# Flamingo block: a reordered front of the alignment and two unused TensorE products

### What does this kernel compute?

```python
def _pairwise_euclidean(a, b):
    ...
    return jnp.sqrt(jnp.maximum(aa + bb - 2.0 * ab, 0.0))
def _align_one(small, large):              # small: 77 context rows, large: 512 normalised tokens
    D = _pairwise_euclidean(small, large)
    R = _dtw_cost(D)      # r[i,j] = D[i,j] + min(up, left, diagonal)
    i_idx, j_idx, valid = _backtrack(R, T_small, T_large)
    contrib = small[i_idx] * valid[:, None].astype(small.dtype)
    return jnp.zeros((T_large, d), dtype=small.dtype).at[j_idx].add(contrib)
...
x = x + jnp.tanh(g_xattn[0]) * _L0_xattn_ref(ctx_1024, _layernorm(x, axis=-1))   # vmap of _align_one
x = x + jnp.tanh(g_ffn[0]) * _L0_ffn_ref(_layernorm(x, axis=-1), ...)            # 64 experts of 64, 8 chosen, 1 shared
x = x + jnp.tanh(g_xattn[1]) * _L1_xattn_ref(_layernorm(x, axis=-1), ctx_1024, ctx_1024, ...)   # 16 heads over 77 keys
x = x + jnp.tanh(g_ffn[1]) * _L1_ffn_ref(_layernorm(x, axis=-1), ...)            # 8 experts of 344, 2 chosen, 1 shared
return x
```

### Which lines change?

- The first stores of distances carry 24 rows instead of 16; the stores of the later rows start only when the first lanes have landed, and the blank values of scr_d are stored earlier in the queue.
- The context is loaded in four transfers (32 and 7 rows, and 32 and 6) instead of two.
- ScalarE takes the root of batches 0 and 1 ahead of the last copies of turned tokens.
- Two products of 128x512, whose result nobody reads, stand on TensorE behind the turn of the context and behind the lane tables (`keep_warm`).
- Prepared weights have four input buffers instead of two, their stores go through ScalarE's queue instead of GpSimd's, and `meet` stands behind groups 7 to 10.
- The first part of the path is stored and loaded at group 22, inside the loop over groups, and the loads of half 1 reverse the source instead of the target.

```diff
@@ -53,13 +53,14 @@
     PAD = COLS - S
     HALF = (KEYS + 1) // 2
     LOWER = KEYS - HALF
-    FIRST_ROWS, DIST_ROWS = 16, 40
+    FIRST_ROWS, DIST_ROWS = 24, 40
     KROWS = 64 + DIST_ROWS
     SLOTS = HALF + CH - 1
     MEET = HALF - 1
     FIRST_SLOT = [0, 64]
     LSLOT = 64 + SLOTS + 1
     MIRROR = 2 * 64 + LOWER - 1
+    CTX_PARTS = [(0, slice(0, 32)), (64, slice(HALF, HALF + 32)), (32, slice(32, HALF)), (96, slice(HALF + 32, KEYS))]
     LANE = LSLOT * CW
     ON_LANE = SLOTS * CW
     assert 2 * HALF - KEYS in (0, 1) and HALF <= DIST_ROWS and 16 * B == 64
@@ -91,7 +92,8 @@
     ROUTE1_BEFORE = {2: [(0, 0), (1, 0), (2, 1), (2, 2)], 3: [(2, 3)], 4: [(2, 4)], 5: [(2, 5)]}
     SPLIT_AT = 2
 
-    MEET_PARTS, VALUE_AT = {9: range(0, 4), 10: range(4, 8), 11: range(8, 12), 12: range(12, CH)}, 16
+    PATH_AT, PREP = 22, 4
+    MEET_PARTS, VALUE_AT = {7: range(0, 4), 8: range(4, 8), 9: range(8, 12), 10: range(12, CH)}, 16
     TURN3 = {5: 0, 7: 1}
     UP, DOWN, WIDE = P, 2 * P, 3 * P
 
@@ -181,7 +183,7 @@
         w_raw = sb("w_raw", [P, 2, WIDE])
         w_hi = sb("w_hi", [P, 2, WIDE], F32R)
         w_lo = sb("w_lo", [P, 2, WIDE], F32R)
-        prep_in = sb("prep_in", [P, 2, WIDE])
+        prep_in = sb("prep_in", [P, PREP, WIDE])
         prep_out = sb("prep_out", [P, 2, WIDE])
         router = [sb("router0", [P, E0]), sb("router1", [P, E1])]
         act_hi = sb("act_hi", [P, 2, 512], F32R)
@@ -332,7 +334,7 @@
         s_sel = sem("router_chosen_weights")
         s_wt = sem("router_weights_ready")
         s_mst = [sem(f"mask0_stored{b}") for b in range(B)] + [sem("mask1_stored")]
-        s_pin = [sem(f"prep_loaded{j}") for j in range(2)]
+        s_pin = [sem(f"prep_loaded{j}") for j in range(PREP)]
         s_pzero = sem("prep_zeroed")
         s_pt = sem("prep_transposed")
         s_pout = sem("prep_copied")
@@ -466,8 +468,8 @@
 
         def later_rows(engine, d):
 
-            engine.wait_ge(s_zero, 16 * -(-LSLOT // SLOTS))
             engine.wait_ge(s_dist, B)
+            engine.wait_ge(s_dld, 16 * 2 * B)
             for b in range(B):
                 store_dist(engine, d, b, FIRST_ROWS, DIST_ROWS, s_dst2[d])
 
@@ -495,19 +497,17 @@
 
             first, last = ON_PARTS[part][0], (HALF, LOWER)[d] if part == 0 else ON_PARTS[part][1]
             engine.wait_ge(s_onst[d], 16 * (part + 1))
-            at_slot, lane_step = (first, 1) if d == 0 else (SLOTS - last, -1)
-            row = first if d == 0 else 64 + LOWER - last
+            row, lane = (first, ON_LANE + CW) if d == 0 else (64 + LOWER - last, CW - ON_LANE)
+            at_cell = first * CW if d == 0 else (SLOTS - last) * CW - (CH - 1) * lane
             for b in range(B):
                 cells = pmask[row:row + last - first, b, PAD * (1 - d):PAD * (1 - d) + COLS].rearrange("i (c w) -> i c w", w=CW)
-                engine.dma_start(cells if d == 0 else cells[:, ::-1, :],
-                                 at(scr_on[d, b], at_slot * CW,
-                                    [[CW, last - first], [ON_LANE + lane_step * CW, CH], [1, CW]])).then_inc(s_path[d], 16)
+                engine.dma_start(cells, at(scr_on[d, b], at_cell, [[CW, last - first], [lane, CH], [1, CW]])).then_inc(s_path[d], 16)
 
         def load_prep(engine, g, r0, r1):
 
-            j = g % 2
-            if g >= 2:
-                engine.wait_ge(s_pt, g - 1)
+            j = g % PREP
+            if g >= PREP:
+                engine.wait_ge(s_pt, g - PREP + 1)
             if r1 - r0 < P:
                 engine.wait_ge(s_pzero, 1)
             for rows, m, src in prep_rows(r0, r1):
@@ -541,6 +541,11 @@
             sp.dma_start(router1_rows[:], r1_w).then_inc(s_rw[1], 16)
             sp.wait_ge(s_pool, 2)
             sp.dma_start(scr_one.rearrange("(p c) -> p c", c=P), ones[0:TOK // P, :]).then_inc(s_one, 16)
+            sp.wait_ge(s_blank, 1)
+            for first in range(0, LSLOT, SLOTS):
+                n = min(SLOTS, LSLOT - first)
+                sp.dma_start(scr_d[:, :, first:first + n].rearrange("b c s w -> (b c) (s w)"),
+                             dl[0:B * CH, 0:n].rearrange("p s w -> p (s w)")).then_inc(s_zero, 16)
             sp.dma_start(w_raw[:, 0, 0:I0], sg0).then_inc(FF_RAW[0][0], 16)
             sp.dma_start(w_raw[:, 0, UP:UP + I0], su0).then_inc(FF_RAW[0][0], 16)
             for k in range(2):
@@ -559,13 +564,8 @@
                     sp.dma_start(w_raw[I0 * k:I0 * (k + 1), j, DOWN:DOWN + P], src).then_inc(FF_RAW[0][j], 16)
 
             raw0(1, 1)
-            for g in range(2):
+            for g in range(PREP):
                 load_prep(sp, g, *prep_span(g))
-            sp.wait_ge(s_blank, 1)
-            for first in range(0, LSLOT, SLOTS):
-                n = min(SLOTS, LSLOT - first)
-                sp.dma_start(scr_d[:, :, first:first + n].rearrange("b c s w -> (b c) (s w)"),
-                             dl[0:B * CH, 0:n].rearrange("p s w -> p (s w)")).then_inc(s_zero, 16)
             sp.wait_ge(s_zero, 16 * -(-LSLOT // SLOTS))
             for b in range(B):
 
@@ -581,9 +581,12 @@
                 load_lanes(sp, d, B - 1, 0, FIRST_ROWS, s_dld)
             later_rows(sp, 0)
             later_lanes(sp, 0)
-            for g in range(2, GROUPS[1]):
+            for g in range(PREP, GROUPS[1]):
                 load_prep(sp, g, *prep_span(g))
-            for part in range(len(ON_PARTS)):
+                if g == PATH_AT:
+                    store_path(sp, 0, 0)
+                    load_path(sp, 0, 0)
+            for part in range(1, len(ON_PARTS)):
                 store_path(sp, part, 0)
                 load_path(sp, part, 0)
             sp.wait_ge(FF[0]["wlo"], 1)
@@ -751,21 +754,7 @@
             pool.wait_ge(s_lc, 1)
             nc.gpsimd.tensor_scalar(lane_columns[:], lane_columns[:], lane_table[:, BASE:BASE + 1], None, ALU.add).then_inc(s_pool, 1)
 
-            def prep_store(g):
-                pool.wait_ge(s_pout, g + 1)
-                pool.dma_start(scr_w1[g], prep_out[:, g % 2, :]).then_inc(s_pst[g % 2], 16)
-
-            for g in range(GROUPS[1]):
-                r0, r1 = prep_span(g)
-                if r1 - r0 < P:
-                    pool.wait_ge(s_pt, g - 1)
-                    nc.gpsimd.memset(prep_in[:, g % 2, :], 0.0).then_inc(s_pzero, 1)
-                if g == 1:
-                    attention_prep()
-                    lanes_laid(pool)
-                if g >= 1:
-                    prep_store(g - 1)
-            prep_store(GROUPS[1] - 1)
+            attention_prep()
 
             def attention():
                 pool.wait_ge(s_aw, 16 * 8)
@@ -877,7 +866,7 @@
                     root(k, b)
                     if k == 0 and b == 0:
                         context()
-                    if b >= 1:
+                    if b >= 1 and not (k == 0 and b == B - 1):
                         high(k, b - 1)
                     if k == 0 and b == 1:
                         lane_tables()
@@ -886,6 +875,8 @@
                 if k == 0:
                     act.wait_ge(s_lc, 1)
                     dist_root(0)
+                    high(0, B - 2)
+                    dist_root(1)
                 if k in (0, 2):
                     high(k, B - 1)
                 if k == 2:
@@ -893,13 +884,13 @@
                     query(B - 1)
 
             act.wait_ge(s_cz, 1)
-            for first, keys in ((0, slice(0, HALF)), (64, slice(HALF, KEYS))):
+            for first, keys in CTX_PARTS:
                 act.dma_start(ctx_sb[first:first + keys.stop - keys.start], ctx_1024[:, keys].rearrange("b k d -> k b d")).then_inc(s_ctx, 16)
             act.wait_ge(s_pool, 2)
             nc.scalar.activation(root_one[:], ones[:, 0:1], ACT.Sqrt)
             nc.scalar.activation(dl, ones[:, 0:CW].unsqueeze(1).broadcast_to([P, SLOTS, CW]), ACT.Copy, scale=0.0).then_inc(s_blank, 1)
             norm(0)
-            for b in range(1, B):
+            for b in range(2, B):
                 dist_root(b)
 
             act.wait_ge(s_gate, 32)
@@ -945,6 +936,11 @@
                 if g >= 2:
                     act.wait_ge(s_pst[g % 2], 16 * (g // 2))
                 nc.scalar.activation(prep_out[:, g % 2, :], ps[7][:, 0:WIDE], ACT.Copy).then_inc(s_pout, 1)
+                if g == GROUPS[1] - 1 - PREP:
+                    nc.scalar.activation(prep_in[:, g % PREP].rearrange("p (n c) -> p n c", c=P),
+                                         ones[:].unsqueeze(1).broadcast_to([P, 3, P]), ACT.Copy, scale=0.0).then_inc(s_pzero, 1)
+                act.wait_ge(s_pout, g + 1)
+                act.dma_start(scr_w1[g], prep_out[:, g % 2, :]).then_inc(s_pst[g % 2], 16)
                 if g == 0:
                     later_lanes(act, 1)
                 if g == 1:
@@ -962,9 +958,12 @@
                                          scale=minus_row[:, h:h + 1]).then_inc(s_hm, 1)
                 if VALUE_AT <= g < VALUE_AT + len(CHUNK_HEADS):
                     value_block(*CHUNK_HEADS[g - VALUE_AT])
```

(19 more changed lines are left out.)

### What did one profiled run look like?

How to read it: one execution, slowest core, us unless ns; L and a number is a source line. 1 busy time by engine, 2 the same in 40 slices (tenths; PEclk the granted TensorE clock), 3 DMA queues, 4 the chain that set the end, 5 groups by cost and what they waited for, 6 DMA issues and landing times.

```text
span 763.2 us, 13274 instructions
## 1 busy us (share of the span) xinstructions
PE 657.4 (86%) x3528; PEld 505.1 (66%) x3528; DVE 573.4 (75%) x1632; ACT 396.4 (52%) x706; POOL 354.0 (46%) x328
## 2 busy tenths in 40 slices
PE   4528530899999999999999869988989999999997
PEld 2215310778888888888888646655768888888885
DVE  6579795877777777777777785789867777777775
ACT  3733220355566556556556644445445555655554
POOL 4012120366666666666666560000256666666664
PEclk9755555589999999999999967999799999999999
DMA  5565453048677777767776200000157656665761
GB/s 147 59 109 153 146 161 63 0 100 180 133 156 155 145 146 157 154 131 156 160 141 148 59 2 1 3 2 12 38 100 161 154 139 155 154 148 133 162 152 56
DMA packets 83117, 86.50 MB, mean 113 GB/s; under 512 B 41078, under 2 KB 62063, under 8 KB 80135
## 3 DMA queue, kind: packets, MB, share of 16 engines
q1 hardware_dynamic: 76876, 79.67, 48.9%
q0 software_dynamic: 1600, 4.92, 1.7%
q10 hardware_dynamic: 4603, 1.47, 1.4%
HBM read 76.84 MB, written 9.17 MB: 113 GB/s over the span
## 4 chain that ended last, share of the span: by engine, by line
PE 71%; DVE 15%; DMA 4%; issue 3%; ACT 2%; POOL 1%; SPq 1%; ACTq 0%; DVEq 0%; POOLq 0%
PE bank L1189 7%; PE bank L1190 7%; PE bank_quad L1345 7%; PE bank L1191 7%; PE bank_pair L1189 7%; PE bank_quad L1342 7%; PE bank_pair L1190 7%; PE bank_pair L1191 7%; PE bank_quad L1343 7%; DVE arena L1665 2%; PE bank_pair L1238 2%; PE bank L1281 2%; DMA scr_d<-arena 2%; DVE rden L1795 1%; DMA prep_in<-in_L_ffn_wd 1%
## 5 line engine op out<-in xcount | busy, mean ns | idle before, releaser
L799 POOL TENSOR_TENSOR act_lo<-arena,act_hi 128x512 fp32r<-128x512 f32 x232 | 300.8, 1297 | 188.5 <-ACT act_hi L989 146.3
L1003 ACT ACTIVATE arena<-bank 128x512 f32<-128x512 f32 x232 | 139.2, 600 | 183.3 <-PE bank L1191 183.3
L1899 DVE TENSOR_TENSOR bank_pair<-arena,bank_pair 128x512 f32<-128x512 f32 x220 | 152.5, 693 | 100.3 <-ACT arena L1003 70.5
L1907 DVE TENSOR_TENSOR arena<-bank_pair,arena 128x512 f32<-128x512 f32 x220 | 152.1, 692 | 15.4 <-DMA arena<-scr_mask 3.2
L989 ACT ACTIVATE act_hi<-arena 128x512 fp32r<-128x512 f32 x232 | 144.3, 622 | 11.9 <-DVE arena L1897 7.5
L1345 PE MATMUL bank_quad<-act_lo,w_hi 128*128 128x512 f32 x232 | 92.9, 401 | 3.5 <-POOL act_lo L799 3.5
L1189 PE MATMUL bank_pair<-xn_hi,w_hi 128*128 128x512 f32 x232 | 93.0, 401 | 1.9 <-DVE arena L1897 1.1
L1189 PE MATMUL bank<-xn_hi,w_hi 128*128 128x512 f32 x232 | 93.1, 401 | 0.0
L1342 PE MATMUL bank_quad<-act_hi,w_hi 128*128 128x512 f32 x232 | 93.0, 401 | 0.0
L1190 PE MATMUL bank<-xn_hi,w_lo 128*128 128x512 f32 x232 | 93.0, 401 | 0.0
L1190 PE MATMUL bank_pair<-xn_hi,w_lo 128*128 128x512 f32 x232 | 92.3, 398 | 0.0
(11 more groups left out here) (252 smaller groups left out, 992.6 us busy)
## 6 DMA issues: line engine op xcount, KB each, us to landing
arena<-scr_mask SPq DMA_DIRECT2D x94, 512.0 KB, 6.2
scr_w<-prep_out POOLq DMA_DIRECT2D x25, 192.0 KB, 2.6
w_raw<-scr_w SPq DMA_DIRECT2D x25, 192.0 KB, 6.5
w_raw<-in_L_ffn_expert_gate_k SPq DMA_DIRECT2D x32, 64.0 KB, 5.8
w_raw<-in_L_ffn_expert_up_k SPq DMA_DIRECT2D x32, 64.0 KB, 5.6
w_raw<-in_L_ffn_expert_down_k SPq DMA_DIRECT2D x64, 32.0 KB, 5.2
prep_in<-in_L_ffn_wg SPq DMA_DIRECT2D x21, 64.0 KB, 1.9
prep_in<-in_L_ffn_wu SPq DMA_DIRECT2D x21, 64.0 KB, 2.0
```

The costliest lines, as they stand in the source:

```text
L799: nc.gpsimd.tensor_tensor(act_lo[:, k % 2, :], act_a[:, k % 2, :], act_hi[:, k % 2, :].bitcast(F32), ALU.subtract).then_inc(FF[f]["alo"], 1)
L1003: nc.scalar.activation(act_s[:, k % 2, :], ps[4 + k % 2][:], ACT.Silu).then_inc(FF[f]["silu"], 1)
L1899: nc.vector.tensor_tensor(ps[6 + i][:], act_s[:, i, :], ps[6 + i][:], ALU.mult).then_inc(FF[f]["t"], 1)
L1907: nc.vector.tensor_tensor(act_a[:, i, :], ps[6 + i][:], mask[:, j, 512 * k:512 * (k + 1)], ALU.mult).then_inc(FF[f]["act"], 1)
```

### How long did it take before?

| what | us |
|---|---|
| median of 3 runs (lowest, highest) | 768.05 (765.27, 769.39) |
| profiled execution: time, span | 764.94, 763.2 |
| TensorE, VectorE, ScalarE busy | 657.4, 573.4, 396.4 |
| context lands | 8.9 |
| wave of 53 slots (L1604 to L1612) | 43.4 to 77.8 |
| search for the meeting column (L1643) | 81.2 |
| copies of the last 12 weight groups (L947) | 84.3 to 110.0 |
| backward walk | 83.9 to 124.8 |
| aligned sum (L1183) | 132.8 |

### What did the forecast say?

Up to about 135 us the kernel was taken as a serial front, with the feed-forward parts untouched; four terms, 2.5 + 2.5 + 2.6 + 0.5 = 8.1 us won, gave 760.0 us, range 755.0 to 764.5 us.

### Faster or slower?

New time over old: 0.9953, so close to no change.

The changed kernel took 763.58 us (median of 20 runs, 761.56 to 767.76), and the kernel before, measured beside it, 767.24 us (765.0 to 774.03). The ratio is 0.9953, with a 95% interval of 0.9936 to 0.997: faster by 3.7 us, less than half of the 8.1 us that were forecast, and close to the upper end of the range (764.5 us).

What follows compares the result with a forecast made beforehand.

Steps and rivals of the forecast that it cites:

- The distances: First batch's distance products and roots: root taken in ScalarE's idle gap, unused products bring TensorE's faster rate; 2.5 us won.
- The way through device memory: Last distances' store to wave start: later rows wait for the first lanes, first stores grow to 24 rows; 2.5 us net.
- The meeting sums: VectorE's 3.35 us wait for meeting sums on TensorE: four buffers and sums two groups earlier leave 0.7 us; 2.6 us won.
- The path: Context rows and path loads without a reversed target: 0.5 us won.
- The rival: Remaining 14 weight groups end after the path is ready, delaying the aligned sum by 12 us, to 772 us; held unlikely.

### Why was the prediction wrong?

**The main cause.** Of the 8.1 us forecast, 3.7 us came. The rest was held back by work for the weight groups in the way of the front: loads of two further groups, which the change put ahead of the first distance stores on the sync engine's queue, and three groups between the sums of the meeting column on TensorE, which it left there when it moved the sums. With these loads moved behind the stores and all sums made in one place, and nothing else altered, the kernel took 757.92 us, a ratio of 0.989 to the kernel before (0.9862 to 0.9919); that is 8.4 us by the ratio and 7.5 us by the medians. With the loads alone moved it took 759.09 us (ratio 0.9922, 0.9896 to 0.9948), an interval that still overlaps a little with the changed kernel's.

**The distances: forecast 2.5 us, the trace shows 2.1.** The size came near, the reason held only in part, and some of it is luck. The root of batch 0 on ScalarE started at 17.75 us and not at 20.2, in the gap that the new order opened for it. The two unused products brought TensorE's faster rate into the products of batch 0, as forecast, and they cost nearly what was forecast, 1 us each: without them the first product of batch 0 started 1.8 us earlier, 0.3 us of it through an earlier context. What they won was no more than that. Without them the last distances were ready at 30.04 instead of 30.41 us and the kernel took 760.99 us (ratio 0.9939, against 0.9953 with them), so that they win nothing that can be measured. The context also landed 1.0 us earlier than before (7.9 against 8.9 us), which the forecast had in its smallest term. The luck: the six traced executions that have the two products and the same order of work on TensorE and ScalarE ended the last distances between 28.0 and 30.9 us, so that this term would read anything from 1.6 to 4.5 us against the one trace of the kernel before.

**The way through device memory: forecast 2.5 us won, 1.0 us lost. This is the step that failed most.** The time from the last distances to the wave was 10.9 us before and 11.9 us after. The traces give the three legs of it. From the end of the distances to the last of their stores the wait grew from 0.4 to 3.3 us; the store itself took 6.2 instead of 5.8 us; and from its landing to the wave it took 2.4 instead of 4.7 us, so that keeping the later rows away did win 2.3 us there. Beside the last store of the kernel before stood only ScalarE's half of the later rows; the sync engine's half was issued from 39.9 us on, in the leg that did win. Two things were missing in the sum.
- The first is the size of the stores. The prediction said in words that they grow by half, but charged too little. The last store of 24 rows took 6.20 us in the changed kernel and 4.9 to 5.5 us in four traces of other kernels with 24 rows, and 4.19 us with 16 rows and the later rows kept away; there the wave started 7.3 us after the last distances. That design was no way out, since slot 16 then waited 7.2 us and the kernel took 766.71 us (ratio 1.002). The rows are written in pieces of 35 values, 140 bytes; where the Trainium skill, "DMA: Bandwidth & Descriptors", section "Why small descriptors are slow (HBM only)", names fixed costs of each small packet, the trace agrees: between 32 and 38 us of the changed kernel the DMA engines were busy about 0.6 of the time and moved some 60 GB/s, while in the kernel before, from 44 to 78 us, they were busy 0.55 of the time and moved 146 GB/s.
- The second is the order of the queue, and it is the larger. Four buffers instead of two put the loads of groups 2 and 3 ahead of the first store. The distances of batch 0 were ready at 22.3 us and stored at 24.5 us, and each later step of the queue waits for a landing before it goes on. With the loads moved behind the stores the wave started at 39.67 instead of 42.27 us, 9.1 us after the last distances: 1.7 us less than before, so that 2.7 of the 3.5 us that the forecast missed here were this order. The prediction did not look at this queue at all. With the loads left ahead and the old transport of rows put back (16 rows, the later rows at once) the wave started 12.6 us after the last distances, so that the new transport by itself wins about 0.7 us.

**The meeting sums: forecast 2.6 us, the trace shows 0.3.** The prediction took the groups ahead of the sums to be what VectorE waited for, and two groups fewer to be the cure. The groups between the sums are what matters. Each of them costs TensorE 3.05 us with its four sums, three of them 9.2 us, while the wave needs about 7.7 us for the 11 slots in between (0.70 us each near its end); hence a wait that moving the sums does not remove. It was 1.28 us with the sums moved two groups further ahead, and none with all of them behind one group and the two loads moved. On top of that, the weight groups ran late in this execution: group 7, the first with sums, started at 67.89 us, against 64.75 us before. The later rows' store landed at 52.1 us, ScalarE copied group 1 only behind their lanes, at 54.3 us (44.4 us before), and the store of a prepared group then took 4.5 us. How much of this belongs to the design is open, since the kernel without the two unused products, with its sums at the same groups, started group 7 at 64.28 us and waited 1.35 us; by that trace the term would be 2.0 us and not 0.3.

**The path: forecast 0.5 us, the trace shows 0.9.** Loads with a forward target are issued in about 0.4 us each instead of 0.81 us, and three of them stand in a row on the chain, for 1.3 us; the last load then took 0.4 us longer to land.

**The rival.** That the groups behind the sums would end after the path and hold the aligned sum back did not come true: after the change TensorE took up group 24 at 116.3 us and the path ended at 130.5 us, and even with 16 groups behind the sums, and the two loads moved, the aligned sum started at 123.5 us.

The terms by the trace are 2.1 - 1.0 + 0.3 + 0.9 = 2.3 us at the aligned sum; the medians say 3.7 us, with an interval of 2.3 to 4.9 us. The difference of 1.4 us is not settled: the profiled execution after was 1.9 us above its median, and from the aligned sum to the end the profiled executions of the eight kernels differ by up to 4 us, in an order that none of the edits explains.

### What carries over to other kernels?

When a change gives a side stream more buffers, look where its extra loads land in the queue that also carries the critical stores: prefetches ahead of them cost both their issue time and, through waits for landings, every step behind. When results that follow a serial engine step by step are interleaved with other work, count the work between the first and the last of them, not the work ahead of the first. Moving part of a contended transfer away pays only as far as the part that stays doesn't grow with it: here it grew from 16 to 24 rows, and the move by itself was worth about 0.7 us.

### What did the hardware show that was not expected?

- The moment at which TensorE's faster rate comes differs much between executions. The granted clock of 10 to 19 us stood at 1.00 in the rows of the kernel before, the level of 2.4 GHz, and yet its products started 0.9 us apart until 18 us and 0.48 us apart afterwards. With the two unused products, TensorE was busy without a pause from about 8 us on. In the profiled execution of the changed kernel the turn of batch 1 still took 1.06 us, at 14.37 us; in that of the kernel with its sums at groups 5 to 8, which is the same up to there, it took 0.73 us at 12.65 us, and the last distances were ready 2.4 us earlier:

```profile
11.71 1.10 PE L1083 MATMUL bank<-ctx_sb,ident 128*128 128x512 f32 x2
12.65 0.73 PE L1104 MATMUL bank_quad<-ident,xn 128*128 128x128 f32 x4
13.31 0.64 PE L1125 MATMUL bank<-arena,ctxT_neg 128*64 128x512 f32 x1
```

  The Trainium skill, "TensorE: Matmul & The Clock Gate", section "Part 1: The HAM clock gate (the "warmup" mystery)", says that the slow state is the default and that activity releases it, and that the moment varies between runs. The rows agree with both, but the spread of 0.5 us either way that the section gives is too small for them: TensorE began its work at 7.6 and 7.9 us, and in the one execution the unused product at 11.71 us already ran at the faster rate, while in the other the product at 15.36 us did not yet.
- The landing of the same store varies widely with what stands beside it: the last 16 rows took 4.19 us with the later rows kept away, and with the later rows of all batches on the other queue 5.82 us in the kernel before, where they were issued together with it (32.59 us), and 8.39 us in the changed kernel with that transport, where they were issued ahead of it (30.79 us).
- A load of the path into a reversed target took 0.81 us to issue on ScalarE's queue, and 0.42 us with the reversal in the source.
